# Vision and text embedding with four attention layers: the patches are gathered into contiguous columns ahead of TensorE, the class token's row is put by ScalarE, and every engine gets a new order

### What is the reference?

```python
patches = x.reshape(B, 3, GRID, P, GRID, P)          # x: 32 x 3 x 224 x 224, P = 16, GRID = 14
patches = patches.transpose(0, 2, 4, 1, 3, 5).reshape(B, NPATCH, 3 * P * P)
tok = patches @ conv_w + conv_b                      # 196 patches, 768 -> 128
cls = jnp.broadcast_to(cls_token, (B, 1, DIM))
h = jnp.concatenate([cls, tok], axis=1) + pos_embed
for i in range(DEPTH):                               # 4 layers, 8 heads of 16
    y = layernorm(h, ln1_w[i], ln1_b[i])
    q, k, v = split(y @ qkv_w[i] + qkv_b[i])
    attn = softmax(q @ k.T * scale)
    h = h + (attn @ v) @ proj_w[i] + proj_b[i]
    y = layernorm(h, ln2_w[i], ln2_b[i])
    h = h + gelu(y @ fc1_w[i] + fc1_b[i]) @ fc2_w[i] + fc2_b[i]
h = layernorm(h, norm_w, norm_b)
...
h = concatenate([h, _L0_txt_ref(x_txt, L0_txt_p)], axis=1)   # 77 text rows from a token tree
h = h + _L0_attn_ref(_layernorm(h), ...)                     # normalised linear attention and an MLP
h = h + _L0_ffn_ref(_layernorm(h), ...)                      # top 2 of 8 experts
```

### Which lines change?

Two image buffers of 48 rows take the place of three of 112, and two buffers `rowed` of [112, 8, 2, 98] are new. ScalarE (for the first image's left halves VectorE) copies both halves of the patches into `rowed`, so that the 98 patches of one pixel column lie side by side; TensorE loads from there. An image's buffer is free when it is copied, not when it is embedded. The class token is brought to the spare partition of the bias tile, the same addition that joins position and bias makes its row, and one activation writes partitions 96 to 98 of h. Both halves of the convolution's weights are loaded ahead of the first image; tokens, positions and biases go ahead of the small layer weights on ScalarE's queue. Every engine's list is in a new order (cut below), and GpSimd has two more waits.

```diff
--- before.py
+++ after.py
@@ -58,8 +58,8 @@
     return ap.rearrange("(a n) -> a n", a=1).broadcast_to([parts, ap.shape[0]])
 
 
-W_ZERO, IDENT_READY, GUARD_ROWS, GAP_ZERO, X_ZERO, H_ZERO = 1, 4, 5, 6, 7, 11
-FIRST_REST = 11
+W_ZERO, IDENT_READY, GUARD_ROWS, X_ZERO, H_ZERO = 1, 4, 5, 6, 10
+FIRST_REST = 10
 OBLK_ZERO = H_ZERO + 2 * STACKS + 1
 OBLK_READY = OBLK_ZERO + 2
 NORMS_ONE = OBLK_READY + 1
@@ -96,20 +96,19 @@
     RIGHT = 64
     ROWS = RIGHT + RW
     TP = GRID * GRID // 2
-    BUFS = 3
-
-    img = [nc.alloc_sbuf_tensor_at(f"emb_img{q}", [ROWS, GRID, IMG], F32, offset=C.room_at + (BUFS - 1 - q) * GRID * IMG * 4)
-           for q in range(BUFS)]
+    BUFS, ROWED = 2, 2
+
+    room = GRID * IMG * 4
+    img = [nc.alloc_sbuf_tensor_at(f"emb_img{q}", [RW, GRID, IMG], F32, offset=C.room_at + (1 + q) * room) for q in range(BUFS)]
+    rowed = [nc.alloc_sbuf_tensor_at(f"emb_rowed{q}", [ROWS, HP, 2, TP], F32, offset=C.room_at + q * room // 2) for q in range(ROWED)]
     w = ph.sb("w", [ROWS, HP, D])
-    pos = ph.sb("pos", [TP, 2, D])
-    conv_bias = ph.sb("conv_bias", [TP, D])
-    first = ph.sb("first", [1, 2, D])
-    cls = ph.sb("cls", [1, NB, D])
+    pos = ph.sb("pos", [CP, 2, D])
+    conv_bias = ph.sb("conv_bias", [CP, D])
     loaded = [ph.sem(f"loaded{n}") for n in range(NB)]
     rest_loaded = ph.sem("rest_loaded")
     set_up = C.set_up
-    (conv_in, pos_in, first_in, gap_zero, copied, embedded, pos_ready, added, cls_ready, cls_out) = (ph.sem(n) for n in (
-        "conv_in", "pos_in", "first_in", "gap_zero", "copied", "embedded", "pos_ready", "added", "cls_ready", "cls_out"))
+    (conv_in, pos_in, gap_zero, copied, left_copied, first_copied, embedded, pos_ready, added, cls_out) = (ph.sem(n) for n in (
+        "conv_in", "pos_in", "gap_zero", "copied", "left_copied", "first_copied", "embedded", "pos_ready", "added", "cls_out"))
 
     tok = ph.sb("tok", [NB, T], I32)
     tf = ph.sb("tf", [NB, 8, T])
@@ -135,9 +134,12 @@
 
     square_bank, x_bank, small_bank, patch_bank = C.bank[0:2], C.bank[4], C.bank[5], C.bank[7]
 
-    def left_half(n):
-        return img[n % BUFS][:, :, :].rearrange("p g (q x) -> p (g q) x", x=PT)[:, :, 0:HP]
-
+    def patch_columns(n, c, at):
+        rows = img[n % BUFS][:, 7 * c:7 * c + 7, :].rearrange("p g (q x) -> p x g q", x=PT)
+        return rows[:, at:at + HP, :, :]
+
+    def by_column(q, r, c):
+        return rowed[q][r:r + RW, :, c, :].rearrange("p x (g q) -> p x g q", g=7)
 
     def load_convolution(half):
         if half == 0:
@@ -146,12 +148,12 @@
         sp.dma_start(w[RIGHT * half:RIGHT * half + RW, :, :], cw[:, :, HP * half:HP * half + HP, :]).then_inc(conv_in, 16)
 
     def load_image(n):
-        if n == 1:
-            sp.wait_ge(set_up, GAP_ZERO)
-        elif n < BUFS:
-            sp.wait_ge(gap_zero, 1 + n // 2)
-        else:
-            sp.wait_ge(embedded, 2 * (n - BUFS) + 2)
+        if n >= BUFS:
+            sp.wait_ge(copied, 2 * (n - BUFS) + 2)
+            if n == BUFS:
+                sp.wait_ge(first_copied, 2)
+            else:
+                sp.wait_ge(left_copied, 2 * (n - BUFS))
         load_rows(n, 0, GRID, loaded[n])
 
     def load_rows(n, low, high, landed):
@@ -180,22 +182,38 @@
 
     def load_positions():
         position = A["L0_tok_pos_embed"][0]
-        act.dma_start(first[:, 0, :], A["L0_tok_cls_token"][0]).then_inc(first_in, 16)
-        act.dma_start(first[:, 1, :], position[0:1, :]).then_inc(first_in, 16)
-        act.dma_start(pos[:, :, :], position[1:NT, :].rearrange("(c p) d -> p c d", c=2)).then_inc(pos_in, 16)
-        act.dma_start(conv_bias[:, :], row(A["L0_tok_conv_b"], TP)).then_inc(pos_in, 16)
+        act.dma_start(pos[0:TP, :, :], position[1:NT, :].rearrange("(c p) d -> p c d", c=2)).then_inc(pos_in, 16)
+        act.dma_start(conv_bias[0:TP, :], row(A["L0_tok_conv_b"], TP)).then_inc(pos_in, 16)
+        act.dma_start(conv_bias[TP:CP, :], A["L0_tok_cls_token"][0]).then_inc(pos_in, 16)
+        for c in range(2):
+            act.dma_start(pos[TP:CP, c, :], position[0:1, :]).then_inc(pos_in, 16)
 
     def right_halves(n):
-        patches = img[n % BUFS][:, :, :].rearrange("p g (q x) -> p (g q) x", x=PT)
+        if n >= ROWED:
+            act.wait_ge(embedded, 2 * (n - ROWED) + 2)
         for c in range(2):
             act.wait_ge(rest_loaded if n == 0 and c == 1 else loaded[n], 48)
-            act.activation(patches[RIGHT:ROWS, TP * c:TP * c + TP, 0:HP], patches[0:RW, TP * c:TP * c + TP, HP:PT],
-                           ACT.Copy).then_inc(copied, 1)
+            act.activation(by_column(n % ROWED, RIGHT, c), patch_columns(n, c, HP), ACT.Copy).then_inc(copied, 1)
+
+    def left_halves(n):
+        act.wait_ge(loaded[n], 48)
+        act.wait_ge(gap_zero, 2)
+        if n >= ROWED:
+            act.wait_ge(embedded, 2 * (n - ROWED) + 2)
+        for c in range(2):
+            act.activation(by_column(n % ROWED, 0, c), patch_columns(n, c, 0), ACT.Copy).then_inc(left_copied, 1)
+
+    def first_left_halves():
+        dve.wait_ge(gap_zero, 2)
+        for c in range(2):
+            dve.wait_ge(rest_loaded if c else loaded[0], 48)
+            dve.tensor_copy(by_column(0, 0, c), patch_columns(0, c, 0)).then_inc(first_copied, 1)
 
     def store_cls():
         act.wait_ge(set_up, H_ZERO)
-        act.wait_ge(cls_ready, 1)
-        act.dma_start(C.h[TP:TP + 1, :, 0, :], cls[:, :, :]).then_inc(cls_out, 16)
+        act.wait_ge(pos_ready, 1)
+        act.activation(C.h[96:CP, :, 0:2, :], pos[96:CP, :, :].unsqueeze(1).broadcast_to([CP - 96, NB, 2, D]), ACT.Copy)\
+           .then_inc(cls_out, 1)
 
     def copy_squares(s):
         for m, M in enumerate((P, Q)):
@@ -215,8 +233,6 @@
         pool.affine_select(out=guard[:, :], in_=guard[:, :], compare_op=ALU.not_equal, fill=1.0,
                            base=-GUARD, pattern=[[-1, 2]], channel_multiplier=1).then_inc(set_up, 1)
         pool.wait_ge(set_up, GUARD_ROWS)
-        pool.memset(left_half(1)[32:64, :, :], 0.0).then_inc(set_up, 1)
-        pool.wait_ge(set_up, GAP_ZERO)
         pool.memset(X[:, :, :], 0.0).then_inc(set_up, 1)
         pool.wait_ge(set_up, X_ZERO)
         pool.memset(C.half[:, :], -0.5).then_inc(set_up, 1)
@@ -243,7 +259,7 @@
         dve.wait_ge(seq, done[0])
 
     def zero_gap(n):
-        dve.memset(left_half(n)[32:64, :, :], 0.0).then_inc(gap_zero, 1)
+        dve.memset(rowed[n][32:64, :, :, :], 0.0).then_inc(gap_zero, 1)
 
     def zero_keys(q):
         if q == 0:
@@ -312,20 +328,17 @@
                       .then_inc(done_turning, 1)
 
     def position_and_cls():
-        dve.wait_ge(first_in, 32)
-        dve.tensor_tensor(cls[:, :, :], first[:, 0:1, :].broadcast_to([1, NB, D]),
-                          first[:, 1:2, :].broadcast_to([1, NB, D]), ALU.add).then_inc(cls_ready, 1)
-        dve.wait_ge(pos_in, 32)
-        dve.tensor_tensor(pos[:, :, :], pos[:, :, :], conv_bias[:, :].unsqueeze(1).broadcast_to([TP, 2, D]),
+        dve.wait_ge(pos_in, 80)
+        dve.tensor_tensor(pos[:, :, :], pos[:, :, :], conv_bias[:, :].unsqueeze(1).broadcast_to([CP, 2, D]),
                           ALU.add).then_inc(pos_ready, 1)
 
     def add_position(n):
         if n == 0:
             dve.wait_ge(set_up, H_ZERO)
-            dve.wait_ge(pos_ready, 1)
+            dve.wait_ge(cls_out, 1)
         dve.wait_ge(embedded, 2 * n + 2)
         dve.tensor_tensor(C.h[0:TP, n, 0:2, :], patch_bank[0:TP, 0:2 * D].rearrange("p (c d) -> p c d", c=2),
-                          pos[:, :, :], ALU.add).then_inc(added, 1)
+                          pos[0:TP, :, :], ALU.add).then_inc(added, 1)
 
     def copy_known(s):
         known = 2 << s
@@ -346,9 +359,13 @@
         if c == 0 and n >= 1:
             pe.wait_ge(added, n)
         pe.wait_ge(copied, 2 * n + c + 1)
+        if n == 0:
+            pe.wait_ge(first_copied, c + 1)
+        else:
+            pe.wait_ge(left_copied, 2 * (n - 1) + c + 1)
         for x in range(HP):
             mm = pe.matmul(patch_bank[0:TP, c * D:(c + 1) * D],
-                           img[n % BUFS][:, 7 * c:7 * c + 7, x:x + PT * (GRID - 1) + 1:PT], w[:, x, :],
+                           rowed[n % ROWED][:, x, c, :], w[:, x, :],
                            start=(x == 0), stop=(x == HP - 1))
         mm.then_inc(embedded, 1)
 
...
@@ -549,6 +567,8 @@
     def first_rstd(i):
         p = i % 2
         pool.wait_ge(var, 2 * i + 2)
+        if i >= 1:
+            pool.wait_ge(rstd, i)
         C.pool_step(pool.tensor_tensor(ve[:, :], mv[p][:, :, 1], C.eps[0:CP, 0:2], ALU.add))
         if i >= 2:
             pool.wait_ge(normed, 2 * i - 2)
@@ -557,6 +577,8 @@
     def second_rstd(i):
         p = i % 2
         pool.wait_ge(var2, 2 * i + 2)
+        if i >= 1:
+            pool.wait_ge(rstd2, i)
         C.pool_step(pool.tensor_tensor(vm[:, :], mm_[p][:, :, 1], C.eps[0:CP, 0:2], ALU.add))
         if i >= 2:
             pool.wait_ge(normed2, 2 * i - 2)
@@ -600,7 +622,7 @@
```

(210 more changed lines are left out.)

735 lines of the change are left out of this document (358 added, 377 removed).

### What did one profiled run look like?

The page is one execution under the profiler, slowest core; times in us unless marked ns, Lnnn a source line. Parts: engine busy times, 40 slices in busy tenths (PEclk is TensorE's granted clock), DMA queues, the critical chain, the costliest instruction groups (busy, mean ns, idle before and its releaser), DMA issues.

```text
span 365.5 us, 8071 instructions; the slowest of 8 cores (357.5 to 365.5 us)
## 1 busy us (share of the span) xinstructions
PE 326.0 (89%) x2879; PEld 265.9 (73%) x2879; DVE 265.8 (73%) x937; ACT 210.9 (58%) x431; POOL 111.3 (30%) x199
## 2 busy tenths in 40 slices
PE   0778998999899998989889879989899899999995
PEld 0768894876777676757767667776677799998994
DVE  6426646676887778858667766977866789999993
ACT  3114442677977987978568756766635245534431
POOL 8110110223252224552352241365665503110000
PEclk9976998699999999999889989999999999999999
DMA  6981732444515321121021112000000303041400
GB/s 123 144 125 49 209 105 73 123 112 97 177 36 149 76 64 41 34 69 47 24 69 62 35 42 70 1 4 2 1 2 1 126 0 126 2 140 17 125 16 17
DMA packets 31410, 24.98 MB, mean 68 GB/s; under 512 B 6138, under 2 KB 30051, under 8 KB 30857
## 3 DMA queue, kind: packets, MB, share of 16 engines
q1 hardware_dynamic: 30891, 24.28, 25.8%
q10 hardware_dynamic: 478, 0.17, 0.2%
HBM read 14.01 MB, written 0.60 MB: 40 GB/s over the span
## 4 chain that ended last, share of the span: by engine, by line
PE 42%; issue 17%; SPq 10%; POOL 9%; DMA 9%; DVE 8%; ACT 3%; POOLq 0%; DVEq 0%
PE bank L1459 7%; PE bank L1468 7%; SPq L528 6%; DMA kst<-att_parts 4%; PE bank L786 3%; PE bank L1219 3%; SPq L521 3%; DMA h<-emb_cls 3%; PE bank L803 3%; PE bank L824 3%; PE bank L774 2%; PE bank L350 2%; DVE att_xm L671 2%; DMA emb_img<-in_x_dram 2%; DVE att_negm L595 2%
## 5 line engine op out<-in xcount | busy, mean ns | idle before, releaser
L595 DVE TENSOR_REDUCE att_negm<-bank 99x2 f32<-99x394 f32 x128 | 68.8, 560 | 16.4 <-PE bank L786 15.7
L701 ACT ACTIVATE att_E<-bank 99x396 f32<-99x396 f32 (+1 forms) x128 | 59.0, 500 | 19.5 <-PE bank L774 17.1
L786 PE MATMUL bank<-kst,qst 112*99 112x396 f32 x128 | 50.1, 416 | 7.5 <-DMA kst<-att_parts 5.0
L774 PE MATMUL bank<-qst,kst 114*99 114x198 f32 (+1 forms) x256 | 49.7, 291 | 0.8 <-DMA qst<-att_gmax 0.3
L774 PEld LDWEIGHTS bank<-qst,kst 114*99 114x99 f32 (+1 forms) x256 | 37.4, 177 | 6.6 <-DMA qst<-att_gmax 1.9
L350 PE MATMUL bank<-emb_w,emb_img 112*98 112x128 f32 x128 | 25.7, 370 | 11.2 <-DMA emb_w<-in_L_tok_conv_w_dram 11.2
L786 PEld LDWEIGHTS bank<-kst,qst 112*99 112x99 f32 x128 | 21.4, 175 | 19.0 <-DMA kst<-att_parts 8.5
L350 PEld LDWEIGHTS bank<-emb_w,emb_img 112*98 112x98 f32 x128 | 24.3, 270 | 11.3 <-DMA emb_w<-in_L_tok_conv_w_dram 11.2
L552 POOL TENSOR_TENSOR att_ve<-att_mv,eps 99x2 f32<-99x2 f32 x16 | 3.4, 212 | 92.4 <-DVE att_mv L609 92.4
L803 PE MATMUL bank<-att_E,vblk 98*32 98x198 f32 (+1 forms) x512 | 28.6, 341 | 0.2
L803 PE MATMUL bank<-att_E,oblk 98*32 98x198 f32 (+1 forms) x512 | 28.5, 340 | 0.0
(11 more groups left out here) (218 smaller groups left out, 812.6 us busy)
## 6 DMA issues: line engine op xcount, KB each, us to landing
qst<-att_parts SPq DMA_DIRECT2D x48, 99.0 KB, 2.6
kst<-att_parts SPq DMA_DIRECT2D x96, 49.5 KB, 2.4
tail_spread<-weights_dram SPq DMA_DIRECT2D x4, 1096.0 KB, 5.8
emb_img<-in_x_dram SPq DMA_DIRECT2D x9, 196.0 KB, 8.0
tail_ew<-in_L_ffn_w_dram SPq DMA_DIRECT2D x1, 1024.0 KB
tail_ew<-in_L_ffn_w_dram SPq DMA_DIRECT2D x2, 512.0 KB
emb_img<-in_x_dram SPq DMA_DIRECT2D x6, 98.0 KB, 4.8
layers_w_qkv<-in_L_tok_qkv_w_dram SPq DMA_DIRECT2D x1, 576.0 KB
```

The source lines that it names most:

```text
L595: dve.tensor_reduce(negm[p][:, c_, g::PAIRS], src, AX.X, ALU.max, negate=True).then_inc(maxed, 1)
L701: act.activation(E[c_][0:nk, g, :, :], score_bank[u % 2][0:nk, 0:2 * NTP].rearrange("p (j t) -> p j t", j=2), ACT.Exp, scale=HD ** -0.5).t ...
L774: mm = pe.matmul(score_bank[u % 2][0:nk, j * NTP:(j + 1) * NTP], kst[q4][0:GUARD + 2, j, g, c_ * CP:c_ * CP + nk], qst[q4][0:GUARD + 2, g, :],
L786: pe.matmul(max_bank[u % 2][0:CP, 0:2 * NTP], qst[q4][0:GUARD, g, c_ * CP:(c_ + 1) * CP], kst[q4][0:GUARD, :, g, :], start=True, stop=True ...
```

### How long did it take before?

| | |
|---|---|
| time, median of 3 | 365.69 us (362.32 to 374.68) |
| the profiled execution | 367.32 us, span of its slowest core (core 6) 365.5 us |
| spans of the cores | 357.5 to 365.5 us |
| granted TensorE clock, by core | 0.956 (core 6) to 1.000 (core 4) |
| busy, core 6 | PE 326.0 us (89%), PEld 265.9 (73%), DVE 265.8 (73%), ACT 210.9 (58%), POOL 111.3 (30%) |

### What was predicted before the run?

It took the first 60 us's chain through the class token's row store, and TensorE's work (busy 73.75 of 80 us in the layers), as bounds. Minus 5, minus 5, plus 2, minus 1: about minus 9, 356.5 us (349.5 to 363.5).

### Did it help?

The kernel now needs 2.3% more time.

The changed kernel takes 373.49 us (median of 4 runs, 372.23 to 374.72), the kernel before 366.31 us on the same chips. The ratio is 1.0227, 95% interval 1.018 to 1.0275: slower by 2.3%, some 7 to 8 us, where 9 us less was forecast. That it is slower is clear of the noise; whether by more than 2% the interval leaves open. Some executions of every kernel show one die slower at a lower granted clock, and the ratios leave these out. The spans of the cores go from 365.1 to 371.2 us. These are lines of the page of the changed kernel, slowest core (core 2): busy time, and the granted clock and GpSimd by fortieths of the span.

What follows compares the result with a forecast made beforehand.

Steps and rivals of the forecast that it cites:

- The class token's row: Start, first image: an activation under a microsecond replaces the row's store (4.1 us alone); first statistics 4 to 6 us earlier.
- The other half of that step: Start: the convolution's second half of weights, loaded ahead of the image, lets TensorE begin on image data sooner; no separate size.
- TensorE's work: Embedding: contiguous weight loads save about 1.0 us per half image, 8 us over eight halves; 4 to 6 us counted.
- The copies: Start: left halves' copies on ScalarE and VectorE, three more ScalarE pairs at 1.60 us, return 1 to 2 us.
- The new order: Layers: the new order of the engines' lists gains 0 to 2 us, which no row prices.
- The strongest way to the other side: Lower clock for longer in the start, or ScalarE's copies holding the first layer's parts: gains lost, about 369 us.
- Slower by over 2%: Whole kernel: the outcome the prediction listed as slower, chance 0.04.

### Why was the prediction wrong?

**Main cause.** The forecast was minus 9 us, and the kernel is 2.3% slower because of the places of two calls in the new lists. On TensorE the first half of the fourth image's embedding stands ahead of the first scores and waits for ScalarE's copies. On GpSimd two short calls stand ahead of the root that VectorE's normalisation of the experts' first rows waits for, where they stood behind it, so that the sum of the second image's attention follows the root at once and runs beside that normalisation. With both places put back and everything else of the change kept, the kernel took 364.4 us, 0.9961 of the kernel before (0.9929 to 0.9993), where the changed kernel took 373.5 us, 1.0227 of it. The embedding alone put back gave 1.0089, GpSimd's call alone 1.0144. That is why it is slower. That it is not 9 us faster even with both put back, but 1.4 us, has its reason in the terms that follow.

**The class token's row: right in size, but it did not carry.** The forecast was that the first layer's statistics start 4 to 6 us earlier without the store of that row, which held them by 4.1 us. They start at 20.3 us, 24.4 before (medians of the cores). The other half of that step missed: with both halves of the weights loaded ahead, TensorE was to begin on image data sooner, and it began at 13.2 us, 11.4 before. Behind the statistics, GpSimd's list now clears the stacks right after the first root, and the two normalising instructions take 3.73 us beside those memsets, 0.60 us before. On the two slowest cores the first transposes of the layers come at 26.06 us, 26.85 before: of 4 us, 0.8 are left. TensorE waited 1.50 us for ScalarE's copies and was embedding until 26.3 us at the lower clock in any case, so what the memsets cost by themselves is not shown; that was not run.

**TensorE's work: right for a half image at the upper clock, mis-sized for eight.** The saving was put at 1.0 us for each half image, 8 us in all, of which 4 to 6 us were to count. At the upper clock, and behind the first halves, 16 weight loads took 2.51 us from first to last start when strided and 1.61 us when contiguous, 0.9 us less; with the patches in place in the new lists they took 2.51 us again. But the busy time of all eight halves fell by 2.5 us only, as the pages of the two kernels say:

```profile
L350 PE MATMUL bank<-emb_w,emb_img 112*98 112x128 f32 x128 | 25.7, 370 | 11.2 <-DMA emb_w<-in_L_tok_conv_w_dram 11.2
L367 PE MATMUL bank<-emb_w,emb_rowed 112*98 112x128 f32 x128 | 23.2, 362 | 18.4 <-ACT emb_rowed L196 13.3
```

Contiguous loads brought nothing at the lower clock: the changed kernel's third half image took 3.10 us at a granted clock of 0.50 (core 2), and strided halves took 3.10 us too, at the same granted clock (patches in place) as well as in the first halves of the kernel before. On the changed kernel's core 2 four of the eight halves ran at a granted clock of 0.50 to 0.61. The first half image took 3.1 us in every kernel, strided or contiguous, though the granted clock was 1.00 there; why stays open.

**The copies: a term that was mis-sized.** The 0.80 us of a copy was taken from the kernel before. In columns a copy takes ScalarE 1.52 us, and there are 14 of them: 14 x 1.52 = 21.3 us against 8 x 0.85 = 6.8 us. The forecast booked 1 to 2 us of delay, for images that "come later on PE", and did not ask what stands behind them in TensorE's list. What stood there was the first scores: TensorE waits 3.06 us for the last pair, embeds 3.27 us, and starts the scores at 43.3 us where they could start at 38.5. The second item's last maximum is 5.9 us late; with that embedding moved it comes 3.8 us sooner, and what holds the other 2.1 us was not traced. With the patches in place, in the same new lists, the kernel took 369.2 us; with the columns kept and the embedding moved, 368.2 us. Either takes most of the wait away. What the column copies cost by themselves once the order is right is not shown: no run has the patches in place and both calls put back.

**The new order: the step that failed.** It was given 0 to 2 us of gain "which no row prices". It holds a gain and losses each larger than that, beside the embedding's place told above. The layers' new order wins back 5.7 us, from +5.9 at the second item to +0.2 at item 15. With the new start but the lists of before behind it, the delay stayed at 4.7 us. Nor is it only a delay taken up: with the embedding moved, the same stretch took 187.0 us, 193.0 before.

Behind item 15's MLP input, three things are lost again. From the first of its two instructions to the end the eight cores of the kernel before took 108.4 to 108.6 us. With only GpSimd's call put back the changed kernel took 109.9 to 110.1 us. As it is, it took 110.9 us on the two cores that kept the upper clock there, and 114.1 to 115.9 us on the six that fell to the lower one for 7 to 10 us. So the rest of the tail's order costs 1.5 us (the kernel before with only the tail of its lists new took 1.0047 of its time). The collision by itself costs 0.8 us of the end, though it makes the experts' first gates 2 us late. The clock that falls behind it costs 3 to 5 us, the largest part. Over all kernels that were run, 32 of 40 cores fell to the lower clock there where the sum runs beside the normalisation, for 7 to 10 us, and 5 of 48, for some 3 us, where it does not. What decides it from core to core is not shown.

**The strongest way to the other side** was a lower clock in the start, and ScalarE's copies holding the first layer, for 369 us, which was the nearer time. Both are there in part: over the first 60 us the cores' mean granted clock was 0.80 to 0.89, where it was 0.91 to 1.00, and copies hold the first scores. But it spoke of the layers' parts on ScalarE, not of a call in TensorE's list, and the tail was not in it. Slower by over 2% had 4 chances in 100. With both calls put back the mean clock of the start was still 0.83 to 0.91; what that costs no run separates.

**VectorE beside GpSimd.** The forecast had no term for this. The three normalising instructions took 2.33 us beside the two of the sum and 0.86 us ahead of them. The Trainium skill, "SBUF — State Buffer", section "Who interferes with whom", says that GpSimd and VectorE share a pair of ports, and that between a VectorE instruction in a two-port mode, which `tensor_scalar` can enter, and a GpSimd instruction whoever issues first has it for the whole instruction, the other being blocked. The trace agrees with that; that these three ran in such a mode no run shows.

### What carries over to other kernels?

A change of order is priced call by call, not as one term: for each call that moved ahead of a critical one, ask when its own inputs are there, by the durations that the change itself gives them. A saving in TensorE's work is priced at the clock that the stretch will have: 0.9 us for a half image at the upper clock, nothing at the lower one here. On GpSimd and VectorE ask as well what runs beside what: a short normalisation on the chain should not fall beside a GpSimd sum or a row of memsets. A wait of some 2 us in TensorE's stream cost 0.8 us here and the lower clock behind it 3 to 5 us, so the first look in a slower trace goes to where the clock row dips and what TensorE waited for just before.

### What did the runs show of the hardware that was not expected?

- ScalarE's copy of 48x784 fp32 took 0.85 us with runs of eight on both sides, 1.52 us reading every 16th element and writing in order, and 1.59 us reading runs of eight and writing 196 apart. VectorE's copy of the same shape, reading every 16th element, took 0.81 us.
- Strided weight loads of 112x98 took at least 241 ns, contiguous ones 161 ns, and at the upper clock they followed each other by 0.167 and 0.107 us. At a granted clock of 0.50 both kinds took 3.10 us from the first to the last start of 16, 0.207 us from one to the next.
- Two `tensor_scalar` instructions of VectorE, from 22.28 us on, took 3.73 us in place of 0.60 us beside a series of nine GpSimd memsets from 22.19 to 26.07 us. The first ended at 25.93 us, just behind the first pause between two memsets (25.84 to 25.90), though the memsets are separate instructions.
